# A two-layer mixer and ternary-FFN kernel: new order at the head, later raw weights, one-term K, finer places

**Profile.** The page is one execution under the profiler, slowest core; times in us unless marked ns, Lnnn a source line. Parts: engine busy times, 40 slices in busy tenths (PEclk is TensorE's granted clock), DMA queues, the critical chain, the costliest instruction groups (busy, mean ns, idle before and its releaser), DMA issues.

```text
span 771.7 us, 10992 instructions
## 1 busy us (share of the span) xinstructions
PE 677.9 (88%) x3066; PEld 296.1 (38%) x3066; DVE 643.0 (83%) x962; ACT 546.3 (71%) x1129; POOL 564.8 (73%) x523
## 2 busy tenths in 40 slices
PE   4447659688979999999989999999899999998998
PEld 2112113234434444435434553334335543343563
DVE  3998999999997988899999998989999999972131
ACT  4764665688997855779998874987997647665530
POOL 2476788996978885796989886878888875942230
PEclk9957569889999999999999999999999999999999
DMA  9733345245333260436241524336042615000001
GB/s 324 221 116 69 95 109 115 58 110 123 96 63 91 72 149 20 111 99 152 75 105 64 136 69 96 87 97 163 16 112 64 170 27 124 15 14 1 1 2 54
DMA packets 40770, 71.04 MB, mean 92 GB/s; under 512 B 3907, under 2 KB 10374, under 8 KB 40710
## 3 DMA queue, kind: packets, MB, share of 16 engines
q1 hardware_dynamic: 38406, 66.15, 34.0%
q10 hardware_dynamic: 2304, 4.20, 1.4%
HBM read 32.06 MB, written 4.72 MB: 48 GB/s over the span
## 4 chain that ended last, share of the span: by engine, by line
PE 42%; POOL 15%; issue 13%; ACT 13%; DVE 11%; DMA 3%; SPq 2%; DVEq 0%; ACTq 0%; POOLq 0%
PE pa L1388 11%; POOL b_ring L972 7%; DVE xr L1163 6%; PE y L1470 3%; PE px L1602 3%; PE pz L1489 3%; ACT junk L677 2%; PE px L1598 2%; PE px L1525 2%; ACT xr L625 2%; PE pz L1485 2%; DMA dtb<-dtu 2%; DVE prod L1180 2%; PE px L1522 2%; PE pz L1543 2%
## 5 line engine op out<-in xcount | busy, mean ns | idle before, releaser
L972 POOL TENSOR_TENSOR b_ring<-dtb,bc 128x512 f32<-128x512 f32 x256 | 324.1, 1281 | 47.3 <-DVE xr L1163 30.7
L625 ACT ACTIVATE xr<-dtb,small 128x512 f32<-128x512 f32 x256 | 175.7, 689 | 58.9 <-DVE prod L1180 52.9
L1163 DVE TENSOR_TENSOR_SCAN xr<-xr,carry,b_ring 128x512 f32<-128x512 f32 x128 | 163.9, 1281 | 12.3 <-ACT xr L625 12.2
L1180 DVE TENSOR_TENSOR prod<-xr,bc 128x512 f32<-128x512 f32 x256 | 173.1, 677 | 0.2 <-PE y L1470 0.2
L1163 DVE TENSOR_TENSOR_SCAN xr<-xr,b_ring 128x512 f32<-128x512 f32 x128 | 156.6, 1223 | 11.5 <-ACT xr L625 6.5
L1388 PE MATMUL pa<-wide,q_w 128*128 128x512 f16 (+1 forms) x384 | 95.6, 380 | 8.4 <-DVE th L1186 2.8
L991 POOL TENSOR_TENSOR hid_raw<-th,hid_raw 128x512 f16<-128x512 f32 (+1 forms) x48 | 55.4, 1158 | 48.8 <-ACT hid_raw L663 48.8
L1470 PE MATMUL y<-prod,small 128*32 128x512 f32 x512 | 75.5, 664 | 6.4 <-DVE prod L1180 6.0
L985 POOL TENSOR_TENSOR hid<-th,hid 128x512 f16<-128x512 f32 x48 | 55.6, 1161 | 26.4 <-ACT hid L650 26.4
L1388 PE MATMUL pa<-xh,q_up 128*128 128x512 f16 x128 | 51.6, 403 | 24.2 <-DVE th L1186 22.5
L1200 DVE SCALAR_TENSOR_TENSOR th<-th,pa 128x512 f32<-128x512 f32 (+1 forms) x48 | 32.6, 679 | 39.4 <-PE pa L1388 19.8
(11 more groups left out here) (197 smaller groups left out, 1209.5 us busy)
## 6 DMA issues: line engine op xcount, KB each, us to landing
bc<-bc_scratch SPq DMA_DIRECT2D x64, 256.0 KB, 3.2
dtb<-dt_sb SPq DMA_DIRECT2D x64, 256.0 KB, 4.2
dtb<-dtu SPq DMA_DIRECT2D x64, 256.0 KB, 4.9
xtok<-in_x_tok SPq DMA_DIRECT2D x8, 512.0 KB, 5.7
xc<-in_x_cm SPq DMA_DIRECT2D x8, 512.0 KB, 6.5
out_cm<-xc ACTq DMA_DIRECT2D x16, 256.0 KB, 2.0
wide<-in_w SPq DMA_DIRECT2D x2, 704.0 KB, 11.8
hid_raw<-in_w_up SPq DMA_DIRECT2D x1, 1024.0 KB, 8.1
```

Source lines behind the costliest of these rows:

```text
L625: nc.scalar.activation(xr[:, n % RING, :], dtb[:, 0, slot, :], ACT.Exp, scale=a_neg[:, k:k + 1]).then_inc(a_done, 1)
L972: nc.gpsimd.tensor_tensor(out=b_ring[:, n % BRING, :], in0=dtb[:, 1, slot, :], in1=bc[:, 0, nb, :], op=ALU.mult).then_inc(b_done, 1)
L1163: nc.vector.tensor_tensor_scan(out=bank, data0=bank, data1=b_ring[:, n % BRING, :], initial=carry[:, v:v + 1] if j else 0.0, op0=ALU.mult, ...
L1180: nc.vector.tensor_tensor(out=prod[:, n % PROD, :], in0=xr[:, n % RING, :], in1=bc[:, 1, nb, :], op=ALU.mult).then_inc(prod_done, 1)
```

**Timings so far.**

| what | value |
|---|---|
| median of 3 runs | 776.77 us (772.60 to 779.54) |
| profiled execution, its own time | 773.34 us |
| its span | 771.7 us |
| TensorE busy | 677.9 us (88%) |
| VectorE busy | 643.0 us (83%) |
| GpSimd busy | 564.8 us (73%) |
| ScalarE busy | 546.3 us (71%) |
| DMA | 71.04 MB, mean 92 GB/s |

**Computes.**

```python
xn = layernorm(x)
# layer 0: selective scan (16 states per channel) + ternary FFN (1024 wide)
dt = softplus((xn @ W_dt_in.T) @ W_dt_out.T + b);  B = xn @ W_B.T;  C = xn @ W_C.T
state[t] = exp(-exp(A_log) * dt[t]) * state[t-1] + dt[t] * B[t] * xn[t]
y[t] = sum_n C[t, n] * state[t][:, n] + D * xn[t]
q(w) = clip(round(w / mean(abs(w))), -1, 1)            # for all six FFN weights
x = x + y + ffn0(xn)                                     # (silu(xn@qu)*(xn@qg))@qd
xn = layernorm(x)
# layer 1: linear attention, 16 heads of 16, + ternary FFN (704 wide)
Q = elu(xn@wq.T+bq)+1;  K = elu(xn@wk.T+bk)+1;  V = xn@wv.T+bv
o = (Q @ (K.T @ V)) / (Q @ sum_t K)
x = x + o @ wo.T + bo + ffn1(xn)                         # (sigmoid(xn@q1)*(xn@q2))@q3
```

**Patch.** It does six things. (1) TensorE runs 24 products of the ones matrix while it waits for the input. (2) At the head ScalarE copies the first transposed tile before the magnitudes of `w_up`, and takes the magnitudes of `w_gate` after the softplus; VectorE makes the first `dtu` in the middle of making `q_up`. (3) The load of `w_down` and of the three layer-1 raw weights (3 MB) is issued behind the first eight broadcasts of the scan, and the magnitudes and ternary form of `w_down` and the magnitudes of layer 1 move into the first slots. (4) The broadcast of the states' block 2 goes behind all four broadcasts of time steps. (5) There are two slots to a unit, and all places are written anew, which is a new order of the pieces on every engine; layer 0's scan output and FFN output may be added in either order. (6) In the last batch K of the second half is made as one term on VectorE, with half as many products in `kv_sum`, and Q's sum goes from GpSimd to VectorE.

```diff
+WARM = 24
+def k_by(m, t):
+    return "DVE" if m == NBATCH - 1 and t >= NT // 2 else "PE"
+def q_by(m, n):
+    return "DVE" if m == NBATCH - 1 else "POOL"
-SLOTS = 364
+BATCH_SLOTS = 2 * UNITS
+SLOTS = 728
...
 # SyncE
-            for n, w in enumerate((w_up, w_gate, w_down)):
+            for n, w in enumerate((w_up, w_gate)):
+                raw_weights(n, w)
+            def late_weights():
+                raw_weights(2, w_down)
+                for n, w in enumerate((w1, w2)):
+                    sp.dma_start(raw1[:, n, 0:KC * F1]...).then_inc(w_raw1, 16)
+                ...
                     states(b, j, 1)
                     time_steps(b, j, 0, 0)
-                    states(b, j, 2)
                     for q in range(1, NQ):
                         time_steps(b, j, 0, q)
+                    states(b, j, 2)
                     states(b, j, 3)
                     if b == 0 and j == 0:
+                        late_weights()
                         attention_weights()
...
 # ScalarE, head
-            magnitudes0(0, 0)
-            magnitudes0(0, 1)
             act.wait_ge(xnt_ps0, 1)
             nc.scalar.activation(xs0[:, 0, 0, :], pz[:, :], ACT.Copy, scale=X_SCALE)
             nc.scalar.activation(xh0[:, 0, 0, :], pz[:, :], ACT.Copy, scale=X_SCALE)
+            magnitudes0(0, 0)
...
-            magnitudes0(1, 0)
-            magnitudes0(1, 1)
+            magnitudes0(0, 1)
             for c in range(KC):
                 act.wait_ge(pre_ps, c + 1)
                 nc.scalar.activation(dt_sb[:, c, :], xr[:, 1 + c, :], ACT.Softplus, ...)
-            magnitudes0(2, 0)
-            magnitudes0(2, 1)
-            act.wait_ge(w_raw1, 4 * 16)
-            for n in range(3):
-                magnitudes1(n)
+            magnitudes0(1, 0)
+            magnitudes0(1, 1)
             for n in range(SLOTS):
-                decay(n + LEAD)
+                if n % 2 == 0:
+                    decay(n // 2 + LEAD)
+                for b in due(n, A_ABS0, 0):        # slot 0
+                    magnitudes_down(b)
+                for k in range(3):                 # slots 2, 10, 12; the first waits for all of w1, w2, w3
+                    for b in due(n, A_ABS1, k):
+                        magnitudes1(b, k)
...
 # VectorE, head
-            quantise0(0)
-            quantise0(1)
-            quantise0(2)
+            quantise0(0, 0)
+            quantise0(0, 1)
+            dve.wait_ge(dt_sum, 1)
+            nc.vector.tensor_tensor(out=dtu[:, 0, :], in0=dt_sb[:, 0, :], in1=xs0[:, 0, 0, :], op=ALU.mult)
+            quantise0(0, 2)
+            for i in range(3):
+                quantise0(1, i)
             for n in range(SLOTS):
-                scan(n)
+                if n % 2 == 0:
+                    scan(n // 2)
+                else:
+                    product(n // 2 - 1)
...
+                for i in range(3):                 # slot 4
+                    for b in due(n, V_WEIGHTS0, i):
+                        weights_down(b, i)
...
+            def k_max(m, t):
+                nc.vector.scalar_tensor_tensor(out=k_all[:, 0, t % 2, :], in0=x_bank("kv", m, t)[:, 0:H], scalar=1.0,
+                                               in1=k_all[:, 1, t % 2, :], op0=ALU.add, op1=ALU.max)
...
 # TensorE
+            pe.wait_ge(const_set, 1)
+            for n in range(WARM):
+                mm(xr[:, 2, 0:P], ones, ones, start=True, stop=True)
...
-                    for term in range(2):
+                    for term in range(terms):      # 1 where K comes from VectorE, else 2
                         last = mm(kv_cols[c], k_all[:, term, t % 2, c * P:(c + 1) * P], vx[:, t % 2, c, :], ...)
```

More of the change, by code:

```diff
@@ L54, with k_count @@
 DOWN16 = sum(f not in POOL_GATES for f in range(FT0))
-SLOTS = 364
+def k_by(m, t):
+    return "DVE" if m == NBATCH - 1 and t >= NT // 2 else "PE"
+def q_by(m, n):
+    return "DVE" if m == NBATCH - 1 else "POOL"
+def k_count(by, m, t):
+    return sum(k_by(b, i) == by for b in range(m + 1) for i in range(NT if b < m else t + 1))
+BATCH_SLOTS = 2 * UNITS
+SLOTS = 728
 def of(first, middle, last):
     return first, middle, middle, last
-A_TANH0 = of((0, 3, 8, 8, 11, 16, 21, 27, 28, 30, 33, 36, 41, 49, 55, 59),
-    (0, 5, 8, 12, 14, 20, 24, 28, 32, 38, 43, 44, 46, 50, 56, 60),
-    (0, 5, 7, 12, 13, 18, 24, 28, 31, 36, 43, 45, 47, 50, 55, 58))
@@ L68 @@
[L68 to L100, removed]
@@ L240 @@
[L240 to L252, removed]
+A_ABS0 = of((0,),
     (0,),
     (0,))
-P_DOWN = of((30, 33, 66, 67),
-    (33, 35, 64, 66),
-    (33, 36, 63, 67))
+A_ABS1 = of((2, 10, 12),
+    (8, 10, 12),
+    (8, 10, 12))
@@ new lines @@
+A_TANH0 = of((1, 9, 16, 16, 23, 26, 43, 49, 55, 59, 63, 67, 86, 101, 111, 117),
+    (-2, 10, 16, 25, 28, 37, 48, 55, 65, 75, 87, 88, 94, 103, 112, 118),
+    (-2, 9, 17, 24, 26, 39, 49, 57, 64, 77, 88, 91, 97, 103, 114, 119))
+A_GATE0 = of((15, 39, 62, 97),
+    (12, 38, 77, 108),
+    (15, 38, 77, 106))
+A_HIGH0 = of((14, 22, 24, 32, 50, 56, 57, 81, 88, 91, 118, 123),
+    (8, 22, 30, 38, 57, 60, 66, 90, 100, 104, 118, 122),
+    (1, 25, 28, 34, 57, 61, 78, 91, 93, 98, 120, 120))
+A_TANH1 = of((104, 116, 124, 133, 145, 147, 161, 175, 180, 188, 198, 207),
+    (109, 115, 125, 134, 148, 150, 160, 175, 181, 187, 196, 212),
+    (108, 121, 126, 126, 141, 153, 161, 165, 185, 198, 199, 225))
@@ new lines @@
+A_HIGH1 = of((109, 125, 131, 135, 155, 156, 166, 178, 188, 190, 199, 215),
+    (117, 125, 135, 136, 157, 158, 172, 179, 189, 190, 208, 214),
+    (124, 124, 138, 141, 150, 164, 171, 182, 189, 211, 234, 246))
+A_NORM0 = of((-64, -64, 2, 2),
+    (-58, -58, 5, 8),
+    (-53, -53, 6, 8))
+A_PARTS0 = of((-54, -48, 6, 10),
+    (-52, -50, 10, 18),
+    (-49, -40, 10, 26))
+A_LOW = of((-40, 21),
+    (-45, 25),
+    (-34, 30))
+A_SP = of((-32, -22, 34, 39),
+    (-33, -21, 31, 35),
+    (-29, -23, 37, 39))
@@ new lines @@
+A_LN = of((-14, 45),
+    (-16, 51),
+    (-16, 50))
+A_TOK = of((77, 77, 138, 140),
+    (87, 90, 139, 143),
+    (89, 90, 130, 133))
+A_NORM1 = of((86, 88, 149, 149),
+    (94, 95, 149, 149),
+    (94, 96, 146, 146))
+A_PARTS1 = of((93, 98, 151, 153),
+    (96, 98, 151, 153),
+    (97, 97, 149, 149))
+A_K = of((102, 107, 116, 121, 156, 163, 168, 173),
+    (100, 111, 114, 121, 158, 164, 170, 175),
+    (101, 112, 115, 119, 150, 153, 158, 177))
+V_K = of((105, 126, 139, 149, 169, 169, 179, 185),
+    (125, 127, 139, 146, 158, 172, 176, 184),
+    (87, 95, 108, 124, 159, 160, 168, 174))
@@ new lines @@
+G_K = of((100, 100, 112, 132, 143, 154, 179, 182),
+    (96, 120, 122, 137, 140, 154, 172, 186),
+    (88, 111, 131, 134, 134, 152, 173, 196))
+V_Q = of((118, 157, 187, 204),
+    (147, 166, 188, 188),
+    (133, 157, 163, 238))
+A_KEEP = of((128,),
+    (127,),
+    (122,))
+A_Q = of((129, 147, 182, 186),
+    (130, 148, 180, 185),
+    (122, 147, 159, 187))
+A_BACK = of((188, 194, 209, 216),
+    (190, 193, 197, 208),
+    (201, 214, 250, 254))
+G_GATE0 = of((16, 43, 67, 105),
+    (21, 55, 86, 111),
+    (20, 42, 83, 109))
@@ new lines @@
+G_LOW0 = of((14, 24, 27, 34, 52, 57, 59, 82, 93, 94, 121, 125),
+    (8, 24, 34, 42, 58, 61, 71, 93, 102, 107, 123, 124),
+    (16, 27, 29, 32, 59, 62, 84, 94, 100, 106, 116, 118))
+G_LOW1 = of((123, 128, 132, 135, 159, 163, 180, 183, 196, 205, 212, 215),
+    (120, 128, 136, 148, 156, 166, 179, 183, 197, 198, 214, 214),
+    (129, 135, 157, 164, 166, 183, 190, 204, 205, 212, 213, 233))
+G_RSTD0 = of((-88, 3),
+    (-80, 4),
+    (-62, 1))
+G_RSTD1 = of((84, 149),
+    (93, 149),
+    (94, 161))
@@ new lines @@
+G_PART0 = of((-52, -42, 35, 48),
+    (-46, -15, 27, 34),
+    (-48, -5, 21, 49))
+G_PART1 = of((99, 101, 154, 154),
+    (100, 105, 155, 155),
+    (100, 102, 171, 180))
+G_ATTN = of((34, 46, 70, 104),
+    (10, 22, 92, 92),
+    (10, 22, 92, 92))
+G_STEP = of((-12, -10, 48, 76),
+    (-16, -2, 52, 73),
+    (-15, -4, 50, 73))
+G_Q = of((142, 150, 185, 190),
+    (133, 151, 185, 186),
+    (167, 174, 176, 186))
+V_GATE0 = of((5, 12, 20, 23, 28, 38, 48, 53, 58, 64, 66, 75, 91, 103, 115, 121),
+    (4, 13, 19, 28, 31, 44, 53, 58, 67, 78, 90, 92, 98, 108, 117, 122),
+    (0, 13, 20, 27, 31, 42, 54, 58, 67, 79, 92, 93, 100, 106, 117, 121))
@@ new lines @@
+V_TIMES0 = of((7, 24, 26, 29, 49, 57, 59, 67, 80, 92, 115, 122),
+    (5, 21, 28, 32, 54, 58, 68, 91, 96, 103, 117, 123),
+    (2, 21, 30, 34, 55, 61, 67, 92, 93, 101, 121, 123))
+V_GATE1 = of((110, 118, 127, 134, 151, 152, 166, 179, 184, 193, 202, 215),
+    (113, 119, 127, 138, 151, 153, 170, 177, 185, 191, 201, 215),
+    (113, 132, 151, 154, 156, 161, 163, 165, 178, 201, 219, 273))
+V_DOWN = of((73, 77, 133, 139),
+    (69, 76, 134, 139),
+    (70, 83, 133, 145))
+V_WEIGHTS0 = of((4, 4, 4),
+    (4, 4, 4),
+    (4, 4, 4))
@@ new lines @@
+V_WEIGHTS = of((17, 20, 21, 23, 24, 26, 32, 33, 34),
+    (19, 21, 23, 25, 27, 29, 31, 33, 35),
+    (19, 21, 23, 25, 27, 29, 31, 33, 35))
+A_SUM0 = of((-96, -96, 0, 0),
+    (-98, -92, -10, -9),
```

(236 more changed lines are left out.)

189 lines of the change are left out of this document (25 added, 164 removed).

**Forecast.** It took VectorE to bound the head, TensorE and VectorE to be nearly full in the middle, and TensorE to pace the tail. 776.8 - 4 - 3 - 2 = 767.8 us; predicted 768 us, range 752 to 781 us.

**After the run.** Run time went up by 1.2%.

The changed kernel is slower. Over 11 runs its median is 782.34 us (777.35 to 787.12), against 772.15 us (768.54 to 779.54) for 11 runs of the kernel before on the same chips; the ratio is 1.0124, with a 95% interval of 1.0097 to 1.0152. The profiled execution took 783.01 us, with a span of 781.4 us.

What follows compares the result with a forecast made beforehand.

Steps and rivals of the forecast that it cites:

- What can be won is VectorE's idle time at the head, some 15 us: Head: VectorE sets the start of the scan, so only its idle time, some 15 us, can be won.
- moving its weight work behind the first scans wins nothing: Head: putting VectorE's own weight work behind the first scans gains nothing, since the scans then queue behind it.
- The first scan starts some 8 us earlier: Head: a shorter chain into the first scan should start it some 8 us earlier.
- It meets the late weights; of the 8 us I leave 4: Head: ScalarE waits for w_down, w1, w2 and w3, VectorE runs dry; 4 of the 8 us gained remain.
- Warm-up gives back up to 4 us: Head: if warm-up speeds the float32 products of 512 columns, two groups of four give back up to 4 us.
- New places close gaps for 3 us in the middle: Middle: no work leaves TensorE or VectorE, so new places only close gaps and level load, for 3 us.
- The tail wins 2 us by shorter K sums: Tail: TensorE paces; halving two pairs of K sums gives 1.8 us, with Q's shorter step some 2 us.
- the three gains: Whole kernel: forecast savings of 4 us at the head, 3 us in the middle and 2 us in the tail.
- The sentence on the strongest way to a slower kernel: Head: ScalarE, held by 3 MB of late weights, stops decays over 10 us after the third unit, for 784 us.

**Why the prediction was wrong.**

The main cause of the slowdown is part 3 of the change, the later loads together with the weight work that moved with them. With this part alone undone the kernel took 775.22 us instead of 782.34 us, which is 7 of the 10 us lost, and with the new head alone, all places but those of the weight work old, it took 784.71 us. Neither half of it is the cause alone: with only the loads early again it took 779.25 us, and with the loads late and the weight work moved behind their landing it took 781.62 us. In the changed kernel VectorE waits 11.8 us for the magnitudes of w_down, whose load, behind the broadcasts in SyncE's queue, has not landed when they are asked for. Moved back to where it stood, the weight work fills waits that are there anyway: with it back VectorE is idle for 15.7 us of the first 60, as against 26.7 us in the changed kernel and 15.3 us in the kernel before. The other 2.8 us of the loss stay with this part undone (775.22 against 772.40 us on the same chip), and nothing tells which of the other parts makes them.

Point by point:

- "What can be won is VectorE's idle time at the head, some 15 us" was right as a bound, and so was that moving its weight work behind the first scans wins nothing. What this step left out is that it can lose: the weight work was what VectorE did while the first broadcasts came in (it made w_down's ternary form up to 33.2 us). With w1's ahead of the second scan, up to 39.8 us, there were still scans to do when ScalarE went into the second block's layer norm at 41.1 us. With the head as before but w1's form later, VectorE waited 5.2 us there.
- "The first scan starts some 8 us earlier" measured 5.8 us (27.57 against 33.35 us). VectorE's idle time ahead of it is 14.3 us before (33.35 us less 19.05 us busy) and 13.6 us after (27.57 less 13.94), so only 0.7 us went. The rest of the lead was w_down's ternary form, which was put off and not saved.
- "It meets the late weights; of the 8 us I leave 4" is the step that failed. The stall was foreseen, and priced at 4 us against a gain that was no gain. It measured 11.8 us on VectorE and 10.4 us on ScalarE, for w_down alone: the layer-1 weights, which this step also counted, were there when ScalarE took their magnitudes at 49.1 us. As the step assumed, the decays stood behind it, and the head, taken as VectorE's idle time up to 60 us, lost 11.4 us instead of winning 4. The length of the stall could have been estimated from the profile before: sixteen issues of broadcasts stand ahead of the load in SyncE's new program, at 0.60 us or more each, which is an estimate of 10 us or more, and the load itself took 12.7 us there from issue to landing.
- "Warm-up gives back up to 4 us": without it the median was 1.9 us higher, with intervals that overlap. In the trace it gave 1.5 us in one group of four products and nothing in the second, which took 1.98 us with and without it. It also put the first copy and all behind it 0.66 us back (10.47 against 9.81 us), so that the first scan came 0.8 us earlier by it.
- "New places close gaps for 3 us in the middle": nothing of that is seen. From the 21st scan to the last the lag only went from 8.0 to 9.7 us, and with all weight work back the kernel with the new places is still 0.36% slower than before.
- "The tail wins 2 us by shorter K sums": the sum for one tile fell from 1.05 to 0.61 us, but from the last scan to the end both kernels take 80.7 us. VectorE's new step for K there waited 10.6 us, in two waits, for ScalarE's exponential. With the weight work and the loads back and the same new tail it was 79.1 us, 1.6 us less, in the one trace of it; why the tail won there and not in the changed kernel is open.
- The sum starts from 776.8 us, the median of three runs; over 11 runs the kernel before takes 772.15 us. So the forecast stood too high by 4.6 us from the start, and the three gains were further off than 768 against 782 us says.
- The sentence on the strongest way to a slower kernel named this mechanism (ScalarE held by the late weights for over 10 us behind the third unit) and 784 us, and both are near what was measured. Slower by over 1% was given a chance of 0.11, which was too small. What it left out is the other half: with that wait gone, 779.25 and 781.62 us, the loss stays for the most part.

What stays open: with the whole head as before, but layer 1's ternary forms still late and no warm-up, the kernel took 787.42 us, more than the changed kernel, though it was idle for less of the first 60 us (21.0 us). About half of its lag is there by the first scan of the second batch (5.3 us). The other half arises in the second and third batch, and no run tells what makes it. The kernel with layer 1's ternary forms back and the new order of the head doesn't show it, and which of these two keeps it away was not tried.

The first four products of 512 columns took 1.93 us behind the warm-up, which had kept TensorE busy from 1.5 us on, and 3.39 us without it. That agrees with a sentence of the Trainium skill, in TensorE: Matmul & The Clock Gate, Part 1: "the default state is throttled, and activity releases the throttle."

**What to carry to other kernels.**

Here work without a near deadline was filler: before moving it, look at which waits of its engine it covers, and count the move as a loss of those waits. When a load is issued later, lay its landing time beside the place of its first user on every engine that works in order; all that stands behind that user, the main loop's steps too, waits with it. An earlier start of the loop is worth only the idle time that went out of its busiest engine, and that sum is read from windows of busy time, not from when the first step begins.

**What the runs showed that I had not expected.**

- One issue of a broadcast on SyncE's queue took 0.60 us at 18 us and 1.46 us at 23 us of the changed kernel. So the sixteen issues ahead of w_down's load, with a pause of 1.4 us for the first dtu, took up the time from 15.5 to 31.9 us.
- The granted clock of the first 20 us reads 1.00 in the kernel before, although its four products of 512 columns took 3.70 us there and 1.93 us behind the warm-up. So that column can't be read as the clock at the start of this trace; the durations of products can be compared.
- A lead of 9 us at the ninth scan was gone by the 33rd in the kernel with the users moved later. VectorE's total work is nearly the same in both (643.0 us before, 646.1 us in that kernel), so a lead in scans, with other work owed, is no lead.
